# Tables from the counts on, first weights in the last step, and a gate exponential on GpSimd: a fused attention and mixture-of-experts kernel

**Profile.** One profiled execution on the slowest core, in us unless ns is written; L12 is line 12 of the kernel. 1 busy time (PEld: TensorE's weight loads), 2 busy tenths in 40 slices (PEclk: granted clock), 3 DMA queues, 4 the chain that ended last, 5 costly groups with the idle time before them and its releaser, 6 DMA issues.

```text
span 1143.1 us, 34934 instructions
## 1 busy us (share of the span) xinstructions
PE 1012.9 (89%) x10453; PEld 789.0 (69%) x10453; DVE 875.4 (77%) x2669; ACT 773.9 (68%) x1913; POOL 703.0 (61%) x1050
## 2 busy tenths in 40 slices
PE   3799999999999999998189999189999999989996
PEld 2566677666677766765189999156666666669986
DVE  5699999999989888887645555178899889856665
ACT  2677777777777777776067778157777777655554
POOL 3466666666667888887623332667888887433331
PEclk8999999999999999999589999589999999999999
DMA  5343212222212222221122222244322222100000
GB/s 159 107 120 82 55 51 56 54 53 56 52 51 63 65 67 67 68 66 37 56 59 70 71 67 63 69 126 124 91 67 70 69 63 61 44 2 15 20 19 24
DMA packets 120711, 73.73 MB, mean 64 GB/s; under 512 B 10736, under 2 KB 115568, under 8 KB 120560
## 3 DMA queue, kind: packets, MB, share of 16 engines
q1 hardware_dynamic: 101552, 51.59, 16.7%
q10 hardware_dynamic: 14912, 11.88, 3.7%
q0 software_dynamic: 4096, 8.40, 2.6%
HBM read 21.68 MB, written 11.60 MB: 29 GB/s over the span
## 4 chain that ended last, share of the span: by engine, by line
PE 31%; DVE 7%; issue 5%; POOL 3%; DMA 3%; ACT 2%; SPq 1%; POOLq 0%; DVEq 0%; ACTq 0%
PE bank L1220 10%; PE bank L1209 9%; DVE wide L616 3%; PE bank L348 2%; DMA stack<-mT 2%; PE bank L393 1%; POOL y_got L944 1%; PE bank L315 1%; PE bank L375 1%; PE bank L334 1%; DVE f_all L795 1%; PE bank L311 1%; ACT prob L503 1%; PE bank L1281 1%; PE bank L381 1%
## 5 line engine op out<-in xcount | busy, mean ns | idle before, releaser
L616 DVE TENSOR_REDUCE wide<-bank 128x2 f32<-128x512 f32 (+1 forms) x576 | 388.7, 678 | 83.7 <-PE bank L307 68.5
L503 ACT ACTIVATE prob<-bank 128x512 f32<-128x512 f32 x576 | 336.8, 592 | 84.8 <-PE bank L329 66.2
L900 POOL TENSOR_SCALAR_AFFINE_SELECT prob<-prob 128x512 f32<-128x512 f32 x384 | 246.1, 647 | 95.5 <-ACT prob L503 93.8
L348 PE MATMUL bank<-prob,vaug 128*32 128x256 f32 (+1 forms) x3072 | 165.3, 333 | 5.2 <-issue 3.9
L1240 POOL COPY w_job<-w_s 128x512 f32 x104 | 66.0, 635 | 154.2 <-PE bank L1209 153.5
L315 PE MATMUL bank<-stack 126*128 126x256 bf16 x768 | 147.8, 273 | 0.0
L334 PE MATMUL bank<-stack 128*128 128x256 bf16 x768 | 146.8, 272 | 0.9 <-ACT prob L503 0.9
L1220 PE MATMUL bank<-w_job,prob 128*128 128x128 f32 x1088 | 139.0, 276 | 1.9 <-issue 1.6
L1231 ACT ACTIVATE prob<-bank,b_job 128x128 f32<-128x128 f32 (+1 forms) x416 | 132.0, 400 | 8.6 <-PE bank L1209 7.8
L348 PEld LDWEIGHTS bank<-prob,vaug 128*32 128x32 f32 x3072 | 81.5, 109 | 78.6 <-issue 46.6
L1220 PEld LDWEIGHTS bank<-w_job,prob 128*128 128x128 f32 x1088 | 131.3, 192 | 5.5 <-issue 4.5
(11 more groups left out here) (186 smaller groups left out, 2029.4 us busy)
## 6 DMA issues: line engine op xcount, KB each, us to landing
stack<-parts SPq DMA_DIRECT2D x576, 64.0 KB
w_s<-e_w ACTq DMA_DIRECT2D x32, 256.0 KB, 3.1
oT<-x_routed SPq DMA_DIRECT2D x72, 64.0 KB, 1.8
y_routed<-oT SPq DMA_DIRECT2D x36, 128.0 KB, 1.9
stack<-mT SPq DMA_DIRECT2D x192, 4.0 KB
out<-x_all SPq DMA_DIRECT2D x16, 128.0 KB, 1.8
b_all<-e_b ACTq DMA_DIRECT2D x2, 512.0 KB, 4.0
x_routed<-hk,x_at POOLq DMA_INDIRECT x64, 2.3
```

The source lines that it names most:

```text
L348: m = nc.tensor.matmul(o, w, (prob0, prob1)[kb][:, g % 2, h], start=kb == 0, stop=kb == 1, skip_group_check=True)
L503: nc.scalar.activation(o, s, ACT.Exp, scale=SCALE).then_inc(exp_done, 1)
L616: nc.vector.tensor_reduce(o, s, AX.X, ALU.max, negate=True).then_inc(max_done, 1)
L900: nc.gpsimd.affine_select(out=t, in_=t, compare_op=ALU.is_ge, fill=0.0, base=0, pattern=[[0, HG], [1, P]], channel_multiplier=-1).then_inc ...
```

**Timings so far.**

| | before |
|---|---|
| median of 3 runs | 1148.78 us (1148.51 to 1149.47) |
| the profiled execution's own time | 1144.85 us |
| its span in the trace | 1143.1 us |
| TensorE busy (share of the span) | 1012.9 us (89%) |
| VectorE | 875.4 us (77%) |
| ScalarE | 773.9 us (68%) |
| GpSimd | 703.0 us (61%) |
| granted TensorE clock, mean | 0.967 |

**Computes.**

```python
x = x + _layernorm(attn(_layernorm(x)))                 # 16 heads of 8, causal
f = _layernorm(x)
for l in range(2):
    f = f + _attn(_ln(f, ln1_w[l], ln1_b[l]), ...)
    h = _ln(f, ln2_w[l], ln2_b[l])
    moe = _token_moe if l % 2 == 0 else _seq_moe
    f = f + moe(h, gate_w[l], gate_b[l], e_w1[l], e_b1[l], e_w2[l], e_b2[l])
x = x + _layernorm(f)

def _combine_weights(logits):
    vals, idx = top_k(logits, 2)
    w = softmax(vals)                                   # two weights per row or sample
    ...
def _token_moe(h, ...): cw = _combine_weights(h @ gw + gb); ...
def _seq_moe(h, ...):   cw = _combine_weights(h.mean(axis=1) @ gw + gb); ...
# each expert: gelu(h @ w1 + b1) @ w2 + b2, 128 -> 512 -> 128
```

**Modification.** In the drain the last sample's x_at (piece 5 of dve_place) moves from the last slot into the tables, behind the eighth of their steps; the tables wait for the last counts only, and for the last places further down. In steps without a current sample the two maxima of dve_top come ahead of the normalisation. The last layer's first two w1 copies (GpSimd), and its first two b1, w2 and b2 copies (VectorE), move from behind the last regular step into it. The exponential of the last three samples' gate difference is computed by GpSimd as e to the power of it, in place of ScalarE's Exp.

```diff
--- before.py
+++ after.py
@@ -96,7 +96,7 @@
         identb = sb("identb", [P, P], BF16)
         maskneg = sb("maskneg", [P, HG, P], BF16)
         ones = sb("ones", [P, P])
-        power = sb("power", [P, 2])
+        power, euler = sb("power", [P, 2]), sb("euler", [P, 4])
         iota_e = sb("iota_e", [P, E])
 
         pre_st = sb("pre_st", [P, 2, 6])
@@ -179,7 +179,7 @@
         x_routed = nc.dram_tensor("x_routed", [E * REG + P, P], F32, kind="Internal").ap()
         y_routed = nc.dram_tensor("y_routed", [JOBS * P, P], F32, kind="Internal").ap()
 
-        const_ok, waited, warm = sem("const_ok"), sem("waited"), sem("warm")
+        const_ok, euler_ok, waited, warm = sem("const_ok"), sem("euler_ok"), sem("waited"), sem("warm")
         vconst_ok, qstack_ok, kstack_ok = sem("vconst_ok"), sem("qstack_ok"), sem("kstack_ok")
         x_zero, x_first, x_rest = sem("x_zero"), sem("x_first"), sem("x_rest")
         small_ld, later_ld = sem("small_ld"), sem("later_ld")
@@ -870,15 +870,17 @@
                 dve_place(first, 1)
             if k == 1 and nxt2 and nxt2.phase == 2:
                 dve_combine(nxt2, 1)
+            if k == 2 and ranked and not cur:
+                dve_top(oldest, 0)
             if k == 2 and older:
                 dve_normalise(older)
-            if k == 2 and ranked:
+            if k == 2 and ranked and cur:
                 dve_top(oldest, 0)
             if k == 3 and ranked:
                 dve_top(oldest, 2)
             if k == 3 and placing:
                 dve_place(first, 4)
-            if k == 3 and placing:
+            if k == 3 and placing and first.v < 2 * B - 1:
                 dve_place(first, 5)
             if k == 3 and older and older.phase == 0:
                 need(dve, post_rstd, NRSTD * (older.v - 2) + 4)
@@ -1059,7 +1061,7 @@
                 spec = "p (" + " ".join(names) + ") -> p " + " ".join(names)
                 return tb[:, 0:size].rearrange(spec, **dict(zip(names[1:], shape[2:])))
 
-            dve.wait_ge(placed, NPLACE * B)
+            dve.wait_ge(placed, NPLACE * B - NPLACE + 4)
 
             t = view([P, E, MAXJ])
             step(nc.vector.tensor_copy(t, counts[:].unsqueeze(2).to_broadcast([P, E, MAXJ])))
@@ -1078,6 +1080,7 @@
             starts = js[:].unsqueeze(1).to_broadcast([P, JOBS, E])
             step(nc.vector.tensor_tensor(t, jobs_wide, starts, ALU.is_ge))
             step(nc.vector.tensor_reduce(mask, t, AX.X, ALU.add))
+            dve_place(Item(2 * B - 1, 1, 1), 5)
             step(nc.vector.tensor_tensor(t, t, starts, ALU.mult))
             step(nc.vector.tensor_reduce(start, t, AX.X, ALU.max))
             step(nc.vector.tensor_scalar(job_e[:], mask, 1.0, None, ALU.subtract))
@@ -1097,6 +1100,7 @@
 
             t = view([P, NT * TOP, E])
             flat = [a[:].rearrange("p t r -> p (t r)") for a in (expert_all, place_all, y_at_all)]
+            dve.wait_ge(placed, NPLACE * B)
             step(nc.vector.tensor_copy(t, flat[0].unsqueeze(2).to_broadcast([P, NT * TOP, E])))
             step(nc.vector.tensor_tensor(t, t, iota_e[:].unsqueeze(1).to_broadcast([P, NT * TOP, E]), ALU.is_equal))
             step(nc.vector.tensor_tensor(t, t, js[:].unsqueeze(1).to_broadcast([P, NT * TOP, E]), ALU.mult))
@@ -1419,7 +1423,7 @@
                 if not isinstance(b, int) or b > 0:
                     act_final(b - 1)
 
-            run_tail(act, act_slot, body, {10: lambda: act_gate(1)})
+            run_tail(act, act_slot, body, {})
             act_final(B - 1)
 
 
@@ -1463,17 +1467,34 @@
             x = x_all[:, bass.ds(2 * u, 2), :]
             nc.vector.tensor_tensor(x, x, hn[:, 0], ALU.add).then_inc(fin_x, 1)
 
+        def pool_first(r):
+            pool.wait_ge(gate_v, CHOSEN)
+            pool.wait_ge(expert_ld[1], 32 * E)
+            pool_w1(JOBS + r, r, entry(chosen[:, r], 0))
+
+        def dve_first(r):
+            dve.wait_ge(bias_ld, 32)
+            dve.wait_ge(expert_ld[1], 32 * E)
+            e = expert_of(chosen[0:1, r, 0:1])
+            dve_b1(1, JOBS + r, r, e)
+            dve_w2(1, JOBS + r, r, e)
+
+        def pool_gate_exp():
+            a, z = EARLY[1]
+            pool.wait_ge(euler_ok, 1)
+            pool.wait_ge(gate_v, G0 + CHOSEN)
+            nc.gpsimd.tensor_tensor(gsm[:, 5, a:z], euler[:, 0:z - a], gsm[:, 4, a:z], ALU.pow).then_inc(gate_a, 1)
+
         def pool_experts():
             def body(b, besides):
-                for r in range(TOP):
-                    pool_w1(JOBS + TOP * b + r, r, entry(chosen[:, r], b))
+                if not isinstance(b, int) or b > 0:
+                    for r in range(TOP):
+                        pool_w1(JOBS + TOP * b + r, r, entry(chosen[:, r], b))
                 if not isinstance(b, int) or b > 1:
                     pool_final(b - 2)
                 besides()
 
-            pool.wait_ge(gate_v, CHOSEN)
-            pool.wait_ge(expert_ld[1], 32 * E)
-            run_tail(pool, pool_slot, body, {10: lambda: pool.wait_ge(gate_v, G0 + CHOSEN)})
+            run_tail(pool, pool_slot, body, {10: pool_gate_exp})
             for b in (B - 2, B - 1):
                 pool_final(b)
 
@@ -1511,12 +1532,6 @@
                 if follow:
                     dve_final_x(b - 1)
 
-            dve.wait_ge(bias_ld, 32)
-            dve.wait_ge(expert_ld[1], 32 * E)
-            for r in range(TOP):
-                e = expert_of(chosen[0:1, r, 0:1])
-                dve_b1(1, JOBS + r, r, e)
-                dve_w2(1, JOBS + r, r, e)
             run_tail(dve, dve_slot, body, {6: lambda: dve_gate_mean(1), 8: lambda: dve_gate(1, [0]),
                                            9: lambda: dve_gate(1, [1]), 10: lambda: dve_gate_weights(1)})
             dve.wait_ge(acc, 2 * (JOBS + TOP * B))
@@ -1558,6 +1573,7 @@
             nc.gpsimd.memset(ident[:], 0.0).then_inc(const_ok, 1)
             nc.gpsimd.memset(maskneg[:], 0.0).then_inc(const_ok, 1)
             nc.gpsimd.memset(power[:], -0.5).then_inc(const_ok, 1)
+            nc.gpsimd.memset(euler[:], float(np.e)).then_inc(euler_ok, 1)
             nc.gpsimd.memset(before[:], 1.0).then_inc(const_ok, 1)
             nc.gpsimd.memset(earlier[:], 1.0).then_inc(const_ok, 1)
             nc.gpsimd.iota(iota_j[:], pattern=[[1, JOBS]], base=0, channel_multiplier=0,
@@ -1581,7 +1597,7 @@
             nc.gpsimd.memset(stack[:, 0, :, 0].bitcast(F32), 0.0).then_inc(qstack_ok, 1)
             run_steps(pool, pool_slot, *RUNS[0])
             pool_jobs()
-            run_steps(pool, pool_slot, *RUNS[1])
+            run_steps(pool, behind(pool_slot, 3 * B, [lambda: pool_first(0), lambda: pool_first(1)]), *RUNS[1])
             pool_experts()
 
         @block.scalar
@@ -1669,7 +1685,8 @@
             dve_tables()
             dve_jobs()
             run_steps(dve, behind(dve_slot, 3 * B - 1, [lambda: dve_gate_mean(0), lambda: dve_gate(0, [0]),
-                                                    lambda: dve_gate(0, [1]), nothing, lambda: dve_gate_weights(0)]), *RUNS[1])
+                                                    lambda: dve_gate(0, [1]), nothing, lambda: dve_gate_weights(0),
+                                                    lambda: dve_first(0), lambda: dve_first(1)]), *RUNS[1])
             dve_experts()
 
         @block.tensor
```

**Outcome.** The kernel needs nearly the same time, 0.34% less.

| | before | changed |
|---|---|---|
| median, runs of both on one chip | 1148.64 us (8 runs) | 1143.97 us (8 runs) |
| ratio | | 0.9966 (95% interval 0.9953 to 0.998) |
| the profiled execution's own time | 1144.85 us | 1143.80 us |
| its span | 1143.1 us | 1142.0 us |
| granted TensorE clock, mean | 0.967 | 0.965 |

By the ratio the kernel is 3.9 us faster (2.3 to 5.4; 1148.64 x 0.0034 = 3.9); the two medians lie 4.7 us apart, which is inside that interval. The two spans differ by 1.1 us only: one execution each, and single executions of either kernel lie several us apart. So the reading goes by stages, from an event inside a stage to another, and not by the clock time of the span.

The account below looks back on a forecast made before the run. Latency chains bound the drain, the switch to the experts and one gate evaluation; elsewhere TensorE sets the pace and nothing changes. Sum 2.1 + 0.1 + 0.9 + 1.1 = 4.2 us, so 1144.6 us, range 1142.9 to 1146.9.

Parts of the forecast that it names:

- The idle VectorE in the drain: Drain: VectorE idles 2.28 us before its last x_at; tables needing only the counts would start about 2.3 us sooner.
- The drain's worth: Drain: tables release the padding stores, which set the end, so the job stage should begin about 2.1 us sooner.
- it is still the padding that ends the drain: Drain's end: last scatter should land near 569.2, just ahead of the padding, whose last store sets the end.
- Maxima ahead of the normalisation: Drain: moving the maxima ahead of a waiting normalisation gives perhaps 0.1 us.
- The first weights: Switch to last experts: copies fit in gaps of the last attention step, saving 0.9 of TensorE's 1.05 us wait.
- The feared delay of GpSimd's masks: Last attention step: copies ahead of GpSimd's last masks and rstd hold it up about 2 us; slower overall given 0.03.
- The gate: Gate inside the experts: two ScalarE table loads of 1.28 us between Gelus; about 1.1 us lost over outputs 20 to 22.

**Why the prediction held, and which term of it was too large.**

The main cause of the 3.9 us (ratio 0.9966, 0.9953 to 0.998) is three latency chains that became shorter, each in another part of the program. By stages the traces give 1.21 us in the drain, 1.09 at the switch to the last experts and 1.56 around the second gate, 3.86 in all, and each part alone gave the same distance again (1.23, 1.09, 1.56). In this pair of traces two other stages became longer, the first expert layer's jobs by 1.18 us and the second layer's attention by 1.40; with these the account comes to 1.3 us, and the spans differ by 1.1.

- **The idle VectorE in the drain: right.** The forecast was that the tables would start about 2.3 us sooner, since the last x_at (the last sample's scatter addresses) stood ahead of them and waited 2.28 us for an earlier scatter to land. They started 0.59 us after the last counts instead of 3.09, and the last job row was ready 2.64 us sooner.
- **The drain's worth: the step that failed.** It was taken for 2.1 us, as if the padding stores would keep their pace. They start sooner, but so that they run beside three of GpSimd's scatters and not one, and from the first to the last SyncE's four issues took 5.14 us instead of 3.64. From the last job row to the job stage's second transposition 11.03 us became 12.46, and of the 2.64 us 1.21 are left. As forecast, it is still the padding that ends the drain: the last scatter was issued at 567.10, the last padding store landed at 571.13. With the drain's part alone it was the same (5.17 us, 1.23 us saved). With the padding held back until all scatters had landed the four issues took 3.68 us again, which shows that the scatters draw them out; in every trace without the drain's change, with one scatter beside them, they took 3.56 to 3.86, and in the three with it, beside three scatters, 4.84 to 5.17. What was drawn out on SyncE is not the issues themselves but what stands between them: the longest issue took 0.33 us (0.35 before), while a register move took up to 0.70 us (0.04 before) and a register operation up to 0.53 (0.19). On ScalarE's queue one issue took 0.69 us (at most 0.41 before). Some neighbours of these are recorded at 0.004 us, so the bounds between single instructions are uncertain here, and what the scatters and the two queues share is not settled. The Trainium skill's page "Perfetto Trace Analysis", section "DMA Instruction — HWDGE (DVE, Sync)", says that the profiled span of such an issue holds the wait for the descriptor generator and its work, not the movement of the data. The trace agrees on the data: SyncE's last padding issue took 0.33 us, and its data had landed 1.53 us after it started.
- **Maxima ahead of the normalisation: 0.1 us forecast, not to be seen.** From the normalisation three steps before the tables to the last counts it took 14.17 to 14.45 us in traces with it and 14.30 to 14.58 in traces without.
- **The first weights: right, a little more than forecast.** The forecast was that the copies fit into gaps of the last attention step and save 0.9 of a gap of 1.05 us. The first expert output came 1.09 us closer to the last attention matmuls (6.51 us became 5.42), with the copies alone as well as in the whole change. The feared delay of GpSimd's masks did not come: the last attention matmuls start 2.58 us after the exponentials that lead to them, before and after.
- **The gate: right in kind, too small.** The forecast was 1.1 us for outputs 20 to 22 of the expert jobs, from two table loads of 1.28 us on ScalarE that GpSimd's power makes needless. These outputs came closer by 1.28 us (8.31 to 7.03), and from output 17 to 23 it is 1.56, since outputs ahead of and behind them had been late too. With the two loads put back while GpSimd kept the exponential, 0.90 us was lost again: the loads are the larger part. For the other 0.66 VectorE's gate weights, which begin 1.75 us sooner after output 17, are the likely cause, which no run shows alone. The Trainium skill's page "ScalarE: Activation LUTs", section "What ACT_TABLE_LOAD costs", puts a switch at about 1.28 us for the load and 1.38 for a drain, 2.66 in all. The load agrees with the trace, the drain does not: with the two loads put back the next Gelu started 2.92 us after the first of them began, two one-column activations included. Two switches at the page's figure would be 5.3 us, an estimate; the measurement decides.

The sum was 4.2 us and the measured 3.9: a drain that was too large by about 1.0 and two small terms that were too small by 0.2 and 0.5 made up for most of each other, and that much of the close total is luck. The three parts alone measured 0.6, 1.3 and 0.5 us, none clear of zero, and 2.3 together (0.0005 + 0.0011 + 0.0004 of 1147.05); at this size the evidence for a part is its distance inside the stage, and only the whole change shows in the time. That the three distances are what the whole time shows is argued from their sum.

**What to carry to other kernels.**

When a wait that blocks a chain in program order is taken away, look at what the chain then runs beside: here work that was ready 2.64 us sooner kept 1.2, because its stores met scatters that used to be ahead of them. Measure a change of a tenth of a per cent by the distance between two events of its own stage, over several traces; the whole time and the end of the span hide it. A function of a few numbers that costs the activation engine two table loads is worth moving to an engine that is idle there.

**What the runs showed that was not expected.**

TensorE's granted clock comes back to its upper level after the drain at a moment that does not follow the start of its work. The granted clock by microsecond (us, PE busy and matmuls, PEclk, DMA share, GB/s), first in the kernel before and then in the changed one:

```profile
579.00:580.00 1.00, 1.00 (x8) 0.66 0.16 46
580.00:581.00 1.00, 1.00 (x12) 1.00 0.20 56
```

```profile
580.00:581.00 1.00, 1.00 (x7) 0.50 0.27 74
581.00:582.00 1.00, 1.00 (x10) 0.95 0.00 0
```

0.50 is the lower level (1.2 GHz) and 1.00 the upper (2.4 GHz). Before, TensorE began at 575.03 and had the upper level from about 579.7; in the changed kernel it began at 574.32 and had it from about 581.1. With the gate's part alone it began at 577.88 and had it from 585. Over all seven traces 4.3 to 7.1 us passed at the lower level from the first transposition on, with no relation to the change. There eight of an expert's matmuls took 1.91 us, and 1.06 at the upper level.

The stage from the second transposition to the job stage's last store took 138.92 us before, with 3.3 us of it at the lower level, and 140.10 after, with 5.8; in the other traces it went from 138.75 (3.0) to 140.18 (6.0). Half of the longer time at the lower level, 1.2 us, is about what the stage is longer (1.18). In this pair of traces that took back the drain's whole 1.2 us, and it is one reason why two spans differ by less than the medians. It does not undo the drain's gain in general: from the last counts to the job stage's last store it took 159.87, 160.33 and 160.99 us in the three traces without the drain's change and 158.88, 159.08 and 159.84 in the three with it (the one with the padding held back left out), 1.1 us less in the mean.

The second attention stage differs from trace to trace too (296.65 us before, 298.05 after, 297.2 to 298.8 in the five other runs). The moved copies are not the cause: the first of them starts 2.6 us before the last attention matmuls, and from the last mask matmul (L311) to these it is 8.13 to 8.15 us in all seven traces. Part of it is one pause near 879 us, with 18.33 us between two query projections in the changed kernel's trace and about 16.2 in that of the kernel before. The pause is in the five other traces too (three projections take 51.1 to 51.3 us in these and the changed kernel's, 49.1 before), also where only the gate's exponential was moved, which runs 200 us later. So it is the one trace of the kernel before that stands apart, and why stayed open. If the pause came with every edit and never before, the whole change would gain about 1.9 us (3.86 less 2.0), which lies below the measured interval of 2.3 to 5.4.
